# Fewer products of no use beside x2's products, and start-up and split work put at other steps

## What was changed

`fill_gap` counts the x2 products that the plan holds for the slot: after the experts are done, a step has three products of no use, but two at slot 1 and one at slots 20 to 27, in the last block too, where no x2 products are issued. At the start two of the four first products of `cond` with Wh move behind the first two fills of x products, and three more products that keep the clock up are put in. The RNN's weights are split at steps 1 and 2 and not both at step 1. The pieces of L3's weight work, the sums for the gate and the load of L3's Wx move by one to nine steps. The products of the sums with the gate's weights move from step 256 to step 255, and experts' products from step 255 to step 256.

```diff
--- before.py
+++ after.py
@@ -58,7 +58,8 @@
 
 ROOM_FIRST = 6
 ROOM_SECOND = 7
-ROOM_TRAIL = 3
+ROOM_LAST = 2
+ROOM_TRAIL = 4
 MIDDLE_ROOMS = (8, 8, 7)
 
 EIGHT = 8
@@ -144,8 +145,10 @@
     def room(u):
         if DRAIN <= u <= SECOND:
             return MIDDLE_ROOMS[u - DRAIN]
+        if u == T - 1:
+            return ROOM_LAST
         if T <= u < DRAIN:
-            return ROOM_TRAIL if u > T else 0
+            return ROOM_TRAIL
         return max((ROOM_FIRST if u < SECOND else ROOM_SECOND) - other_products(u), 0) if u > 0 else 0
 
 
@@ -252,7 +255,7 @@
 
     OCTETS = T // LAID
     act_load = [2 * len(gelu_in[u]) + 2 * len(evac_in[u]) + len(act_fills[u]) + len(xT_in[u]) + 2 * (2 <= u - SECOND < 2 + FILLS)
-                + 1.6 * (0 <= u - L3_STEP - 16 < GATES) for u in range(UNITS)]
+                + 1.6 * (0 <= u - L3_STEP - 18 < GATES) for u in range(UNITS)]
     lays_in = [[] for _ in range(UNITS)]
     for o in range(2 * OCTETS):
         first = 0 if o < OCTETS else SECOND
@@ -606,7 +609,7 @@
                 if s == L3_STEP - 1:
                     sp.dma_start(wx[:], L3_Wh.rearrange("(k p) n -> p k n", p=P)).then_inc(wh3_in, 16)
                 store_experts(s)
-                if s == T - 4:
+                if s == T - 2:
                     sp.wait_ge(wh3_split, 1)
                     sp.wait_ge(h0_z, 1)
                     sp.dma_start(wx[:], L3_Wx.rearrange("(k p) n -> p k n", p=P)).then_inc(wx_in, 16)
@@ -841,17 +844,20 @@
             keep_warm()
             keep_warm()
             max_row(0)
-            first_h_product(2)
+            keep_warm()
+            keep_warm()
+            transposes(0, up_ps)
             max_spread(0)
-            transposes(0, up_ps)
             keep_warm()
-            first_h_product(3)
+            keep_warm()
             pe.wait_ge(late_rows_in, 16 * len(LATE_ROWS))
             late = NROWS - NEARLY
             nc.tensor.transpose(vec_bank[:, NEARLY:NROWS], late_rows[0:late, :], ident[0:late, 0:late]).then_inc(vec_ps, 1)
             pe.wait_ge(wx_in, 16)
             pe.wait_ge(xT_ready, HALVES)
             for fill in range(FILLS):
+                if fill > 1:
+                    first_h_product(fill)
                 for r in range(2 * HALVES):
                     x_product(start_banks[fill], fill, r, x1[:, 0:BLOCK], fill_ps, False)
                 if fill == 1:
@@ -907,7 +913,7 @@
                     for i in range((ROOM_FIRST - len(products_in[u]) - 2 * len(early_in[u])) // 2):
                         mm(bulk0[:, 0:TOK], ones[:], up_w[:, 0, 0, 0:TOK], True, True)
                 if LAST_UNIT < u < UNITS - 1:
-                    for i in range(3):
+                    for i in range((ROOM_SECOND - other_products(u)) // 2):
                         mm(up_ps[:, 0:TOK], ones[:], up_w[:, 0, 0, 0:TOK], True, True)
 
             LAST_UNIT = max(evac_unit.values())
@@ -925,7 +931,7 @@
 
             def logits_of_sums():
                 pe.wait_ge(span_w_ready, 4)
-                pe.wait_ge(sums_ready, 1)
+                pe.wait_ge(sums_ready, 2)
                 pe.wait_ge(last_sums_ready, 3)
                 mm(logits, ones[0:1, 0:B], gate_b_sb[0:1, :], True, False)
                 for n in range(3):
@@ -950,8 +956,9 @@
                     lstm_step(s, wh16)
                 r = rnn_at(s)
                 if r is not None:
-                    if r[2] == 0:
-                        pe.wait_ge(w1_split, 2)
+                    if r[2] < 2:
+
+                        pe.wait_ge(w1_split, r[2] + 1)
                     rnn_step(*r)
                 if first_h3_at(s) is not None:
 
@@ -961,13 +968,11 @@
                 fill_gap(s)
                 if s == MOD_STEP + 2:
                     mod_products()
-                if s == L3_STEP + 10:
+                if s == L3_STEP + 12:
                     max_row(2)
-                if s == L3_STEP + 12:
+                if s == L3_STEP + 14:
                     max_spread(2)
                 if s == T:
-                    pe.wait_ge(h0_copied, 1)
-                    logits_of_sums()
                     for slot in (BLOCK - 2, BLOCK - 1):
                         for k in range(HALVES):
                             mm(logits, h_seq[:, slot, k], span_w[:, 3, k], False, False)
@@ -980,6 +985,9 @@
                     zero_bank(1)
                 if s < DRAIN:
                     expert_products(s)
+                if s == T - 1:
+                    pe.wait_ge(h0_copied, 1)
+                    logits_of_sums()
 
             pe.wait_ge(rnn_tanh, T)
             for k in range(HALVES):
@@ -1263,9 +1271,8 @@
                 if 0 < s < T:
                     lstm_gates(s)
                     lstm_cell(s)
-                if s == 1:
-                    split_rnn_high(0)
-                    split_rnn_high(1)
+                if s in (1, 2):
+                    split_rnn_high(s - 1)
                 if s == 2:
                     load_scale(rnn_scale, 1)
                 if s == T - 1:
@@ -1283,8 +1290,8 @@
                     take_fill(*fill)
                 for n_x, k in xT_in[s]:
                     take_xT(n_x, k, early_bank(n_x, None))
-                if 0 <= s - L3_STEP - 16 < GATES:
-                    split_high_3(s - L3_STEP - 16)
+                if 0 <= s - L3_STEP - 18 < GATES:
+                    split_high_3(s - L3_STEP - 18)
                 if s == MOD_STEP:
                     nc.scalar.activation(silu[:], columns("cond", COLS), ACT.Tanh, scale=0.5).then_inc(silu_act, 1)
                 if s < DRAIN:
@@ -1589,34 +1596,38 @@
                 dve.wait_ge(first_high, GATES + which + 1)
                 split_low(up_scale[:, 1:2], w1[:, which], w1_16[:, :, which]).then_inc(w1_split, 1)
 
+            FIND_AT = (1, 3, 4, 6, 7, 8, 9, 10)
+
             def prepare_l3(i):
 
 
-                if 1 <= i <= HALVES * GATES:
+                if i in FIND_AT:
+
+                    i = FIND_AT.index(i) + 1
                     k, gate = divmod(i - 1, GATES)
                     if i == 1:
                         dve.wait_ge(wh3_in, 16)
                     nc.vector.tensor_reduce(w_max_of[:, i - 1:i], wx[:, k, gate * D:(gate + 1) * D], AX_X, ALU.max,
                                             apply_absolute_value=True).then_inc(max_parts, 1)
-                elif i == 9:
+                elif i == 11:
                     dve.wait_ge(h0_z, 1)
                     nc.vector.tensor_copy(first_h3_sb[:], bulk0[:, 0:GATES * COLS]).then_inc(h0_copied, 1)
                     dve.wait_ge(max_parts, HALVES * GATES + 1)
                     find_max(2, w_max_of[:])
-                elif i == 11:
+                elif i == 13:
                     max_of_row(2)
-                elif i == 13:
+                elif i == 15:
                     power_3.append(top_power(2))
-                elif i == 14:
+                elif i == 16:
                     power_3.append(inverse_power(2, power_3[0]))
-                elif i == 15:
+                elif i == 17:
                     find_scales(2, power_3[1])
-                elif 20 <= i < 20 + HALVES * GATES:
-                    gate, k = divmod(i - 20, HALVES)
+                elif 22 <= i < 22 + HALVES * GATES:
+                    gate, k = divmod(i - 22, HALVES)
                     cols = slice(gate * D, (gate + 1) * D)
                     dve.wait_ge(high_ready, gate + 1)
                     last = split_low(gate_factor(2, gate), wx[:, k, cols], wh16_3[:, :, k, cols])
-                    if i == 19 + HALVES * GATES:
+                    if i == 21 + HALVES * GATES:
                         last.then_inc(wh3_split, 1)
 
             power_3 = []
@@ -1691,7 +1702,7 @@
 
 
                 of_block, tokens = piece(BLOCKS - 1, 1)
-                if s == T - 12:
+                if s == T - 15:
                     nc.vector.reduce_sum(last_sums[:, 0], x1[:, tokens].rearrange("p t h b -> p (h b) t"),
                                          AX_X).then_inc(last_sums_ready, 1)
                 if s == T - 3:
@@ -1705,10 +1716,11 @@
                                          rnn_h[:, (BLOCKS - 1) % 2, of_block.start:BLOCK - RNN_LAG - 1
                                                ].rearrange("p t h b -> p (h b) t"),
                                          AX_X).then_inc(last_sums_ready, 1)
-                if s == T - 5:
-
-                    dve.wait_ge(sum_part, sum(len(parts) for parts in SUM_PIECES[:-1]))
-                    for n in range(3):
+                if s in (T - 14 + RNN_LAG, T - 13 + RNN_LAG):
+
+                    if s == T - 14 + RNN_LAG:
+                        dve.wait_ge(sum_part, sum(len(parts) for parts in SUM_PIECES[:-1]))
+                    for n in (0, 1) if s == T - 14 + RNN_LAG else (2,):
                         last = nc.vector.reduce_sum(sums[:, n], sum_parts[:, n, 0:6 - (n == 2)].rearrange("p i c -> p c i"),
                                                     AX_X)
```

(5 more changed lines are left out.)

## What the kernel has to compute

```python
def lstm(x, h, Wx, Wh, b):        # L0 and L3: 256 steps, h is (8, 256), Wh is (256, 1024)
    z_t = x_t @ Wx + b + h @ Wh
    i, f, o, g = sigmoid, sigmoid, sigmoid, tanh of the four quarters of z_t
    c = f * c + i * g
    h = o * tanh(c)

x1  = x + lstm(x, cond, L0_Wx, L0_Wh, L0_b)
x1  = x1 + rnn(x1, cond)          # L1: h = tanh(x_t @ Wx + b + h @ Wh), 256 steps
x2  = x1 + experts(x1, cond)      # L2: gate from sums of x1 over all time and over thirds of it,
                                  # two of four experts weighted by it, and a shared one;
                                  # each gelu(x1 @ w1 + b1) @ w2 + b2, 256 -> 1024 -> 256
out = x2 + lstm(x2, cond, L3_Wx, L3_Wh, L3_b)
```

## Baseline

| | |
|---|---|
| three runs | 1336.27, 1335.67, 1330.39 us |
| median | 1335.67 us |
| profiled execution, its own time | 1332.73 us |
| its span | 1330.9 us |
| mean granted TensorE clock | 0.994 of full |
| PE busy | 1306.1 us (98%) |
| DVE busy | 1098.0 us (82%) |
| ACT busy | 752.6 us (57%) |
| chain that ended last | PE 80%, DVE 15%, ACT 3%, issue 1% |
| `up<-up_w,ones` (no use), 300 records | 77.6 us, mean 395 ns |

### One profiled run, no edit

How to read it: one execution, slowest core, us unless ns; L and a number is a source line. 1 busy time by engine, 2 the same in 40 slices (tenths; PEclk the granted TensorE clock), 3 DMA queues, 4 the chain that set the end, 5 groups by cost and what they waited for, 6 DMA issues and landing times.

```text
span 1330.9 us, 58294 instructions
## 1 busy us (share of the span) xinstructions
PE 1306.1 (98%) x23256; PEld 1130.3 (85%) x23256; DVE 1098.0 (82%) x8253; ACT 752.6 (57%) x2953; POOL 0.6 (0%) x6
## 2 busy tenths in 40 slices
PE   9999999999999999999999999999999999999997
PEld 8777888888888888889888888888888888888776
DVE  4888888888888888888878878888887888877776
ACT  3777765666665666665646555554545555453443
POOL 0000000000000000000000000000000000000000
PEclk8999999999999999999999999999999999999999
DMA  5364120010100101010020010100101001010000
GB/s 147 119 222 154 66 81 12 11 50 17 53 11 12 50 11 51 19 42 11 11 97 18 10 58 18 42 18 11 58 10 50 18 29 47 11 58 10 10 3 10
DMA packets 28612, 57.79 MB, mean 43 GB/s; under 512 B 3168, under 2 KB 12980, under 8 KB 27572
## 3 DMA queue, kind: packets, MB, share of 16 engines
q1 hardware_dynamic: 28188, 54.03, 12.0%
q10 hardware_dynamic: 152, 0.04, 0.0%
HBM read 34.67 MB, written 19.40 MB: 41 GB/s over the span
## 4 chain that ended last, share of the span: by engine, by line
PE 80%; DVE 15%; ACT 3%; issue 1%; POOL 0%; DVEq 0%; POOLq 0%
PE z_half L665 30%; PE up L665 20%; PE down L665 19%; PE z_rnn L665 6%; PE bulk L665 4%; DVE prod L1435 2%; DVE cell L1441 2%; ACT cell L1093 2%; DVE zs L1429 2%; DVE h_seq L1452 2%; DVE h L1457 2%; DVE o_scaled L1446 1%; DVE h L1453 1%; DVE rnn_zs L1485 1%; ACT z_half L1114 0%
## 5 line engine op out<-in xcount | busy, mean ns | idle before, releaser
L665 PEld LDWEIGHTS z_half<-h,wh 128*128 128x128 f16 x16320 | 445.3, 96 | 130.4 <-DVE h L1457 109.3
L665 PE MATMUL z_half<-h,wh 128*128 128x16 f16 x16320 | 489.1, 170 | 15.0 <-DVE h L1457 7.3
L1093 ACT ACTIVATE cell<-zs 128x32 f32<-128x32 f32 x1020 | 214.3, 229 | 344.9 <-DVE zs L1429 344.0
L665 PE MATMUL up<-x,up_w 128*128 128x256 f32 (+1 forms) x1352 | 316.6, 359 | 0.1
L665 PE MATMUL down<-hid,down_w 128*128 128x256 f32 (+1 forms) x1350 | 315.8, 359 | 0.0
L1429 DVE TENSOR_REDUCE zs<-z_half 128x32 f32<-128x64 f32 x1020 | 211.7, 224 | 118.4 <-PE z_half L665 112.3
L1147 ACT ACTIVATE tanh_c<-cell 128x8 f32<-128x8 f32 x1024 | 213.5, 209 | 168.4 <-DVE cell L1441 128.8
L665 PEld LDWEIGHTS down<-hid,down_w 128*128 128x128 f32 x1350 | 228.9, 190 | 21.0
L665 PEld LDWEIGHTS up<-x,up_w 128*128 128x128 f32 x1352 | 229.0, 190 | 20.8 <-ACT hid L1175 0.2
L1435 DVE SCALAR_TENSOR_TENSOR prod<-cell 128x16 f32<-128x16 f32 x1024 | 175.2, 171 | 54.6 <-ACT cell L1093 6.1
L1457 DVE TENSOR_TENSOR h<-h_seq,h 128x8 f16<-128x8 f32 x1024 | 170.4, 166 | 26.7
(11 more groups left out here) (200 smaller groups left out, 784.5 us busy)
## 6 DMA issues: line engine op xcount, KB each, us to landing
expert_out<-y SPq DMA_DIRECT2D x36, 256.0 KB, 2.1
wh<-expert_out SPq DMA_DIRECT2D x28, 256.0 KB, 6.0
x_products<-y SPq DMA_DIRECT2D x12, 512.0 KB, 2.7
xz<-x_products SPq DMA_DIRECT2D x6, 1024.0 KB, 4.8
up_w<-in_L_cond_ew_dram SPq DMA_DIRECT2D x4, 1024.0 KB, 7.9
down_w<-in_L_cond_ew_dram SPq DMA_DIRECT2D x4, 1024.0 KB, 9.2
x_rows<-in_x_dram SPq DMA_DIRECT2D x16, 128.0 KB
wx<-in_L_cond_Wx_dram SPq DMA_DIRECT2D x2, 1024.0 KB, 7.6
```

The source lines that it names most:

```text
L665: return nc.tensor.matmul(out_ap, lhsT, rhs, start=start, stop=stop, skip_group_check=True)
L1093: nc.scalar.activation(cell[:, m, 1:1 + GATES].rearrange("p g b -> p (g b)"), zs[:, m].rearrange("p g b -> p (g b)"), ACT.Tanh, scale=gate ...
```

## Measured

The edit hardly moved the run time (-0.29%).

The changed kernel takes 1330.13 us (median of 17 runs, 1326.19 to 1332.16) where the kernel before took 1335.60 us (17 runs, 1329.47 to 1339.28). The ratio is 0.9971, with a 95% interval of 0.9959 to 0.9983, or 3.9 us less: faster, by less than half a per cent. The two profiled executions have spans of 1330.9 us before and 1328.6 us after.

A forecast was written before the change was run, and what follows sets the result against it. Steps were taken as bound by TensorE's work or by the way from h through VectorE and ScalarE to the next h. 4.7 + 0.5 + 1.0 = 6.2 us gained, near 0 with a clock fall; between, 1332 us, range 1327 to 1339.

The forecast's parts named there:

- largest term: Slots 20 to 27 of the block before the last: TensorE bounds these eight steps; one product of no use left gains 4.7 us.
- the RNN's weights: Near the start: splitting them in two steps gains about 0.5 us of the 3.4 us step from 32.49.
- L3's weight pieces: Last 32 steps of the first pass: four take 3.0 to 3.2 us; moving sums away from splits saves about 1 us.
- The light steps of the last block: Slots 20 to 27: steps no shorter; even chance of a clock fall, up to 1.08 us a step, taking back most gain.
- The start: Clock already at 0.50, so added products first run slowly, then two first products at full clock: 0, within 1 us.
- The gate's products: Moved between steps 256 and 255, in exchange with experts' products: an exchange of equal size, no gain counted.

## Looking back

### Why the prediction was right, and which of its steps were not

The prediction was 1332 us, within half a per cent of before; measured were 1330.13 us and a ratio of 0.9971 (0.9959 to 0.9983). Its largest term was right in kind and size. That the total came so close is in part luck: 1332 us was the middle between 6.2 us gained without a fall of the clock and near 0 with one, the fall came and cost 1.4 us, and the terms of the RNN's weights and of the way between the passes were missed as well.

**The main cause, right in kind and size.** The kernel became faster because eight steps of the second pass lost work that bound them. These steps, in the block before the last, held two x2 products and three products of no use on TensorE and took 3.05 us each, while a step there needs only 2.47 us. With one product of no use they take 2.47 us: 24.39 us became 19.77 us, 4.62 us gained, where 4.7 us was forecast (its own figures, 24.39 less 19.6, give 4.8). With only this edit in the kernel before, it took 1327.03 us beside 1335.83 us (ratio 0.9956, 0.9931 to 0.9980), and its eight steps took 19.77 us. With three products of no use put back in every step after the experts, so that this edit is taken out of the changed kernel together with the light steps of the last block, it took 1333.99 us, with no gain over the kernel before (ratio 1.0013, 0.9997 to 1.0029). With three put back in the last block alone it took 1329.17 us on the same chip; these two kernels differ only in the eight steps, and by 4.8 us. Everything else in the change sums to nothing that the times can tell: by that interval it lies between 0.4 us faster and 3.9 us slower.

**L3's weight pieces, right in size.** About 1 us was forecast from moving the sums away from the splits. The stretch gained 1.04 us in the first pair of profiles, and takes 103.3 to 103.4 us in all six profiles with the moved pieces against 104.35 and 104.48 us in the two without. A step of 3.21 us, in which the next piece of the split followed three sums on VectorE, became 2.60 us, and one of 3.06 us with a sum and a piece became 2.72 us. The search for the largest weight also takes less, which the forecast did not name: a step of 2.84 us became 2.61 us. A step of 3.00 us became 2.62 us, but its work moved to one that went from 2.46 to 2.79 us. The collision in the kernel before (timeline of DVE):

```profile
...
664.69 0.73 DVE L1712 TENSOR_REDUCE sums<-sum_parts 128x16 f32<-128x96 f32 x3
...
665.35 0.47 DVE L1417 SCALAR_TENSOR_TENSOR wh<-wx,up_scale,wh 128x256 f16<-128x256 f32 x1
...
```

One collision is new. The sum of the last h and the last piece of the split now follow each other on VectorE and make the last step of the first pass late, 3.02 us instead of 2.63 (timeline of all engines after):

```profile
...
667.69 0.54 DVE L1710 TENSOR_REDUCE last_sums<-h_seq 128x16 f32<-128x224 f32 x1
...
668.13 0.48 DVE L1424 SCALAR_TENSOR_TENSOR wh<-wx,up_scale,wh 128x256 f16<-128x256 f32 x1
...
670.20 0.96 PE L668 MATMUL z_half<-h,wh 128*128 128x16 f16 x32 [0.47 <-DVE h L1464]
...
```

**The RNN's weights, wrong.** The forecast that splitting them in two steps gains about 0.5 us took away a collision without asking where the second half lands. The second step went from 3.40 to 2.74 us, and the third from 2.47 to 3.19 us, since its RNN products wait for the second split (timeline of PE after):

```profile
...
33.34 0.96 PE L668 MATMUL z_half<-h,wh 128*128 128x16 f16 x32 [0.20 <-DVE h L1464]
34.94 0.36 PE L668 MATMUL z_rnn<-rnn_h,w 128*128 128x16 f16 x8 [0.64 <-DVE w L1424]
...
```

In sum the two steps take 5.93 us against 5.87 us: the cost moved, and none was saved.

**The light steps of the last block, wrong in size.** Slots 20 to 27 of the last block have one product of no use each and no x2 product. A fall of the clock in these light steps was given an even chance, at up to 1.08 us a step. In all four profiles with the light steps the clock fell there, for 17 to 20 us; in the four with three products of no use in each of these steps it did not. But a light step has idle time on TensorE, so at 1.2 GHz it takes 2.52 us, not 3.5. The price per step had been read from a dense step, one with three products of no use. Only the first dense step behind them, at 3.58 us, costs 1.1 us. The whole is 1.42 us: 26.13 us in the changed kernel against 24.71 us with three products kept in the last block.

**The start, "0, within 1 us", wrong.** The first step's products started 1.90 us earlier, 0.27 us of it gained before the first rows were transposed. The forecast's reason was that the clock is already low when the change acts. That was so in the one profile at hand and is not a property of the kernel. From the first transposed rows to the first step's products the old start took 18.17 us with the clock up all the time, and 23.03 us with it down from 10 to 20 us. The changed start took 19.72 us with the clock up and 21.40 us with it down from 9 to 13 us; once, with a longer low stretch, 23.06 us. So the changed start costs 1.55 us by itself. In the first pair of profiles it was 1.6 us shorter all the same, because the clock was low for 3.4 us there and for 10.2 us in the kernel before. With the old start put back the kernel took 1327.71 us (ratio to the kernel before on its chip 0.9975, 0.9953 to 0.9997), and with the changed start 1330.49 us on another chip (0.9964, 0.9944 to 0.9984): no difference in the mean is shown either way. Whether the denser start makes a long low stretch rarer is open, but the times suggest it. In each of the five sets of 10 to 31 runs with the old start the slowest run is 8.1 to 10.9 us above the fastest, and in each of the five sets of 9 to 17 runs with the changed start 1.4 to 6.6 us.

**The gate's products, an "exchange of equal size", not borne out in the first pair of profiles.** The way from the last step of the first pass to the first of the second went from 17.11 to 18.74 us, because the clock fell amid many products of few columns: two products of zeros took 1.03 us after and 0.60 us before. All five profiles with the move fell there. With the move undone one kernel kept 17.12 us, but the kernel before with only the eight steps' edit fell too (18.80 us). The fall, 1.6 us, is the cause of the longer way; that the move makes it likelier is suggested by five out of five against one out of three, and no more.

The Trainium skill, TensorE: Matmul & The Clock Gate, section Part 1: The HAM clock gate, says that the gate goes by how busy the array was of late, and that its timing runs freely and does not begin anew with the kernel. On the first the last block agrees: the clock was down where PE was busy 1.56 of 2 us and up where it was busy 1.89. On the timing the traces agree as well: the same start-up program took 18.17 and 23.03 us, and the low stretch where the experts end was of different length in two profiles of one kernel.

**The two terms that nobody forecast.** The plain steps are 0.13% longer in the profile after (148.41 against 148.22 us for 60 steps), 1.2 us in all. That is not the change: the kernel before with only the eight steps' products taken out has the same steps there and takes 148.42 us, and no other profile but that of the kernel before is under 148.39 us. It belongs to the chip or the time of the profile before, which the runs do not separate. The 0.77 us where the experts end is the other length of the same fall.

### What to carry to other kernels

Work that is there only to hold the clock up belongs in steps that have room for it: count what the step already holds, and where that fills it, leave the filler out, but keep it where nothing replaces it. Price a fall of the clock by whether the step is bound by TensorE: here a light step lost 0.05 us and a dense one 1.1 us. Before a difference of two profiles is put down to the program, look at where the clock was low in each, and take a second profile of the same kernel.

### What the runs showed of the hardware

A short look at how busy TensorE is does not tell whether its clock will fall. Between the passes of the changed kernel PE was busy 0.71 and 0.76 of the two microseconds from 672 us on and all of the two from 674 us on, with many products of 4 to 32 columns among them, and the granted clock went from 1.00 to 0.50 during 675 to 677 us. In the kernel before PE was busy 0.54 of the microsecond from 675 us on, and the clock stayed at 1.00.

The spread of the kernel before may have an explanation in this: its runs on one chip lie near 1330.0 us with a mean clock of 0.996, near 1331.6 us with 0.995 (1.6 us more, as much as a fall between the passes), and from 1333.1 to 1339.3 us with 0.994 or less. That the runs above 1333 us are those with a low clock at the start is an inference from these means: the one profile of this kernel, with its clock low from 10 to 20 us, is of a run of 1332.73 us with a mean clock of 0.994, and no run above 1333 us was seen in a profile.
